# Last block of the query pass worked by halves of channels; key pass begins with the products of the high part of x

**Profiler page.** The page is one execution under the profiler, slowest core; times in us unless marked ns, Lnnn a source line. Parts: engine busy times, 40 slices in busy tenths (PEclk is TensorE's granted clock), DMA queues, the critical chain, the costliest instruction groups (busy, mean ns, idle before and its releaser), DMA issues.

```text
span 784.9 us, 15108 instructions; the slowest of 8 cores (781.3 to 784.9 us)
## 1 busy us (share of the span) xinstructions
PE 700.4 (89%) x5624; PEld 577.2 (74%) x5624; DVE 666.8 (85%) x937; ACT 546.1 (70%) x1126; POOL 465.9 (59%) x272
## 2 busy tenths in 40 slices
PE   1006899999999999999987999999999999999997
PEld 0003799999999999999875777777777777777775
DVE  5876899999999999999988999999997455555555
ACT  0001477777777777777656778887887999999994
POOL 0500699999999999999954334433441445444543
PEclk9556999999999999999999999999999999999999
DMA  8990000000000000000006788778777455655662
GB/s 255 325 328 28 1 3 1 2 1 1 2 2 2 1 1 2 1 2 2 1 28 135 188 172 190 181 186 186 177 182 182 150 191 198 214 193 195 204 212 110
DMA packets 109679, 86.96 MB, mean 111 GB/s; under 512 B 70692, under 2 KB 87976, under 8 KB 109608
## 3 DMA queue, kind: packets, MB, share of 16 engines
q1 hardware_dynamic: 109608, 86.01, 38.8%
HBM read 35.39 MB, written 33.82 MB: 88 GB/s over the span
## 4 chain that ended last, share of the span: by engine, by line
PE 63%; DVE 20%; issue 6%; SPq 5%; DMA 2%; ACT 1%; POOL 1%; DVEq 1%; POOLq 0%; ACTq 0%
PE ps L1312 17%; PE ps L1435 10%; PE ps L1280 8%; PE ps L1484 7%; DVE arena L1064 5%; PE ps L1306 5%; SPq L367 5%; DVE ps L1071 5%; DVE arena L1043 4%; PE ps L1227 4%; PE ps L1265 4%; PE ps L1496 3%; DVE arena L1055 3%; DMA X<-x_in 2%; DVE arena L953 2%
## 5 line engine op out<-in xcount | busy, mean ns | idle before, releaser
L953 DVE TENSOR_TENSOR arena<-ps,arena 128x1536 f32<-128x1536 f32 (+1 forms) x192 | 291.7, 1569 | 4.8 <-PE ps L1306 4.5
L459 POOL TENSOR_TENSOR arena<-arena 128x512 f16<-128x512 f32 x64 | 74.4, 1162 | 118.2 <-DVE arena L1055 118.2
L446 POOL TENSOR_TENSOR place<-arena 128x1536 f32<-128x1536 f32 x32 | 111.0, 3468 | 53.8 <-DVE arena L953 53.7
L469 POOL TENSOR_TENSOR arena<-arena 128x512 f32<-128x512 f32 x64 | 81.4, 1271 | 98.5 <-ACT arena L710 98.5
L1312 PE MATMUL ps<-consts,arena 128*128 128x128 f32 x912 | 115.8, 275 | 1.5 <-DVE arena L953 1.0
L1312 PEld LDWEIGHTS ps<-consts,arena 128*128 128x128 f32 x912 | 100.8, 141 | 14.6 <-ACT X L582 10.8
L446 POOL TENSOR_TENSOR arena<-arena 128x1536 f32<-128x1536 f32 x31 | 107.7, 3475 | 5.4 <-DVE arena L953 5.3
L1415 PE MATMUL ps<-arena 128*128 128x258 f16 x768 | 96.0, 274 | 6.9 <-DVE arena L1077 1.2
L1404 PE MATMUL ps<-wk_parts,arena 128*128 128x256 f16 x768 | 95.7, 275 | 4.4 <-POOL arena L459 4.4
L1415 PEld LDWEIGHTS ps<-arena 128*128 128x128 f16 x768 | 69.0, 96 | 33.7 <-DVE arena L1077 23.0
L1435 PE MATMUL ps<-arena,place 128*128 128x512 f16 x384 | 88.4, 379 | 0.0
(11 more groups left out here) (167 smaller groups left out, 1348.5 us busy)
## 6 DMA issues: line engine op xcount, KB each, us to landing
x_store<-arena SPq DMA_DIRECT2D x64, 256.0 KB, 2.5
arena<-x_store SPq DMA_DIRECT2D x64, 256.0 KB, 3.1
out_dram<-X SPq DMA_DIRECT2D x31, 512.0 KB, 3.0
X<-x_in SPq DMA_DIRECT2D x13, 1024.0 KB, 24.0
X<-x_in SPq DMA_DIRECT2D x6, 512.0 KB, 17.3
arena<-arena SPq DMA_TRANSPOSE x64, 3.1
consts<-consts_in SPq DMA_DIRECT2D x1, 616.0 KB
out_dram<-X SPq DMA_DIRECT2D x2, 256.0 KB, 2.2
```

Source lines behind the costliest of these rows:

```text
L446: nc.gpsimd.tensor_tensor(total, prod[:, rows, 0:KW, :], prod[:, rows, 2 * KW:TAPS, :], ALU.add).then_inc(sum_two, 1)
L459: nc.gpsimd.tensor_tensor(x_parts[:, u % X_SLOTS, 1, :, :, :].rearrange("p t h m -> p (t h m)"), xs[:, u % 2, :, :, :].rearrange("p t h m ...
L469: nc.gpsimd.tensor_tensor(q_sb[:, par, h, :], q_sb[:, par, h, :], q_act[:, par, h, :], ALU.add).then_inc(q_ready, 1)
L953: return nc.vector.tensor_tensor(prod[:, r:r + 2, tap:tap + taps, :].rearrange("p r k (g c) -> p r k g c", c=GC), tap_weights(pair)[:, h, ...
```

**Timings so far.**

| | before |
|---|---|
| time, median of 2 runs | 786.76 us |
| profiled execution, own time | 786.87 us |
| its span (core 6, the slowest of 781.3 to 784.9 us) | 784.9 us |
| busy: TensorE matmul, VectorE, ScalarE, GpSimd | 89%, 85%, 70%, 59% |
| chain that ended last: TensorE, VectorE, issue, rest | 63%, 20%, 6%, 11% |
| clock granted to core 6, mean | 0.967 |

**Task.**

```python
q = softplus(Wq x + bq); k = softplus(Wk x + bk); v = Wv x + bv      # 8 heads of 32 channels
kv = einsum('bpmn,bpcn->bpmc', k, v)                                 # sum over all pixels n
norm = 1.0 / einsum('bpnc,bpc->bpn', q, sum(k, axis=-1) + EPS)
out = einsum('bpnm,bpmc,bpn->bpcn', q, kv, norm)
x = x + out
```

**Change tried.** The first pair of the key pass goes through `k_first`: the eight products with the high part of x are issued once that part is there, and the four with its low part follow, where `k_of` waited for the low part ahead of all twelve. In the query pass the last block (t = 31) is worked by halves of channels from the numerators on, with banks 0 and 1 for the numerators of the first half, 2 and 3 for those of the second, and banks 0 and 1 for the turned result. TensorE's order becomes numerators of the first half, turn of block 30, numerators of the second half, turn of each half. VectorE divides the first half of block 31 before it adds block 30, and one filling product instead of two stands ahead.

```diff
@@ -237,6 +237,7 @@
         Y_BANK, Y2_BANK = 2, 3
         KZ_BANK, KX_BANK = 0, 4
         QZ_BANK, NUM_BANK, OUT_BANK = 0, 2, 6
+        LAST_NUM = (QZ_BANK, NUM_BANK)
         GN_BANK = 0
         FOLD_BANK = 6
         K_BANK = 6
@@ -313,6 +314,8 @@
         ratio_ready = sem("ratio_ready")
         out_mm = sem("out_mm")
         out_ready = sem("out_ready")
+        num_last = sem("num_last")
+        out_last = sem("out_last")
         N_CONST, N_WKQ = 4, 3
         block = ctx.enter_context(nc.Block())
@@ -424,7 +427,7 @@
                     sp.dma_start(out_v[:, :, done], X[:, :, done]).then_inc(out_stored[t % 2], 16)
             for h in range(HALVES):
-                sp.wait_ge(out_ready, NB + h)
+                sp.wait_ge(out_last, h + 1)
                 sp.dma_start(out_v[:, h, PIX - BP:PIX], X[:, h, PIX - BP:PIX]).then_inc(out_stored[1], 16)
             for par in range(2):
@@ -1148,15 +1151,36 @@
                     dve.wait_ge(out_mm, 2 * (t + 1))
                     nc.vector.tensor_tensor(xa, ps[:, OUT_BANK:OUT_BANK + 2, :], xa, ALU.add).then_inc(out_ready, 1)
-                for t in range(NB):
+                for t in range(NB - 1):
                     if t > 0:
                         add_output(t - 1)
                     divide(t, t % 2)
+                def divide_last(h):
+                    dve.wait_ge(num_last, h + 1)
+                    dve.drain()
+                    bank = LAST_NUM[h]
+                    parts = ps[:, bank:bank + 2, 0:2 * NUM_COLS].rearrange("p b (j n) -> p b j n", j=2)
+                    nc.vector.reciprocal(rden[:, :, h, :].rearrange("p (b j) g -> p b j g", j=2), parts[:, :, :, P:NUM_COLS])
+                    dve.drain()
+                    if h == 0:
+                        dve.wait_ge(out_mm, 2 * (NB - 2))
+                    for b in range(2):
+                        chunks = slice(2 * b, 2 * b + 2)
+                        ins = nc.vector.tensor_tensor(ratio[:, 1, chunks, h, :].rearrange("p c (g e) -> p c g e", g=4),
+                                                      parts[:, b, :, 0:P].rearrange("p c (g e) -> p c g e", g=4),
+                                                      rden[:, chunks, h, :].unsqueeze(3).to_broadcast([P, 2, 4, P // 4]), ALU.mult)
+                    ins.then_inc(ratio_ready, 1)
+                divide_last(0)
+                add_output(NB - 2)
+                divide_last(1)
                 for h in range(HALVES):
                     xa = X[:, h, PIX - BP:PIX]
                     dve.wait_ge(out_mm, 2 * (NB - 1) + h + 1)
-                    nc.vector.tensor_tensor(xa, ps[:, OUT_BANK + h, :], xa, ALU.add).then_inc(out_ready, 1)
+                    nc.vector.tensor_tensor(xa, ps[:, QZ_BANK + h, :], xa, ALU.add).then_inc(out_last, 1)
             involution()
             attention()
@@ -1391,6 +1415,19 @@
                 groupnorm_x1(1)
                 keep_busy(Y_BANK, WARM_UP)
+                def k_first():
+                    z = ps[:, KZ_BANK, :].rearrange("p (t m) -> p t m", t=2)
+                    for xp, wp in ((0, 0), (0, 1), (1, 0)):
+                        if wp == 0:
+                            pe.wait_ge((x_high, xs_ready)[xp], 1)
+                        for t in range(2):
+                            for h in range(HALVES):
+                                ins = mm(z[:, t, :], x_parts[:, 0, xp, t, h, :], wk_parts[:, wp, h, :],
+                                         start=((xp, wp, t, h) == (0, 0, 0, 0)), stop=((xp, t, h) == (1, 1, 1)))
+                    ins.then_inc(kz_mm, 1)
                 def k_of(u, par):
                     pe.wait_ge(xs_ready, u + 1)
@@ -1417,7 +1454,8 @@
                                          start=(u == 0 and t == 0 and (kp, xp) == (0, 0)), stop=(u == PAIRS - 1 and t == 1 and kp == 1))
                     ins.then_inc(kx_done, 1)
-                for u in range(PAIRS):
+                k_first()
+                for u in range(1, PAIRS):
                     k_of(u, u % 2)
                     if u >= 3:
                         kx_add(u - 3, (u - 3) % 2)
@@ -1497,6 +1535,22 @@
                                      start=True, stop=True, is_transpose=True)
                         ins.then_inc(out_mm, 1)
+                def numerators_last(h):
+                    pe.wait_ge(q_ready, 2 * NB - 1 + h)
+                    for c in range(BR):
+                        o = c % 2 * NUM_COLS
+                        ins = mm(ps[:, LAST_NUM[h] + c // 2, o:o + NUM_COLS], q_sb[:, 1, h, c * P:(c + 1) * P], kv_w[:, h, :], start=True, stop=True)
+                    ins.then_inc(num_last, 1)
+                def turn_last(h):
+                    pe.wait_ge(ratio_ready, 2 * NB - 1 + h)
+                    for c in range(BR):
+                        ins = mm(ps[:, QZ_BANK + h, c * P:(c + 1) * P], ratio[:, 1, c, h, :], ident,
+                                 start=True, stop=True, is_transpose=True)
+                    ins.then_inc(out_mm, 1)
                 for t in range(NB):
                     par = t % 2
                     if t > 0 and ahead(t, 1):
@@ -1504,12 +1558,19 @@
                         q_of(t + 1, 1 - par, 1)
                     if t == NB - 1:
-                        pe.wait_ge(qz_read, 2 * t + 1)
-                        keep_busy(QZ_BANK, 2)
+                        pe.wait_ge(qz_read, 2 * NB)
+                        keep_busy(QZ_BANK, 1)
+                        numerators_last(0)
+                        turn(t - 1, 1 - par)
+                        pe.wait_ge(ratio_ready, 2 * t)
+                        numerators_last(1)
+                        turn_last(0)
+                        turn_last(1)
+                        return
                     if t > 0:
                         turn(t - 1, 1 - par)
                     numerators(t, par)
-                turn(NB - 1, 1)
             involution()
             attention()
```

**Estimate beforehand.** The key pass was taken as bound by VectorE (busy 10.00 of 10.00 us), the last block as 5.33 us in series. 786.76 - 1.07 (key pass) - 1.0 (last block) = 784.7, rounded to 784.8 us; range 783.3 to 786.6.

**Effect.**

| | before | after |
|---|---|---|
| time, median | 786.45 us (35 runs) | 784.55 us (36 runs) |
| profiled execution, own time | 786.87 us | 784.57 us |
| its slowest core, span | 784.9 us | 782.6 us |

What follows compares the result with a forecast made beforehand.

Steps and rivals of the forecast that it cites:

- The last block: Block 31 at the end of the query pass: by halves, only the second half stays on the path, gaining an estimated 1.0 us.
- the numerators: Block 31, second half: they start about 0.3 us later and take 1.0 us instead of 2.07.
- the multiplications: Block 31 on VectorE: working by halves saves 0.65 of 1.29 us.
- an addition: End of block 31: one addition of 0.65 us goes from the end.
- a second reciprocal, drains and the wait behind block 30's addition: Block 31: costs set against the savings, put at 0.9 us together.
- the turn: Block 31: saves nothing much, since its halves overlapped before.
- The key pass: Its start: first bias moves from 418.42 to about 417.35, and VectorE's gain of 1.07 us reaches the pass's end.
- The argument from the slow rate: Key pass start: first result ready by about 417 even at the slow rate; VectorE's scalings until 417.35 come first.
- The way to end slower: TensorE's clock falls, last products at half rate: up to 3 us, time about 788; chance of over 2% slower 0.01.
- an overstated term: Start of the key pass: the gain of 1.07 us from VectorE's idle time ahead of its first bias.

**Why the sum came out right, and which step was wrong.**

The kernel became faster by 0.23% (ratio 0.9977, 0.9971 to 0.9982), about 1.8 us, where 2.0 were forecast; the time, 784.55 us, lay near the forecast of 784.8. The main cause is the last block by halves: the time from GpSimd's last sum to the last addition fell from 5.38 to 4.31 us on every core. With that part of the change alone the time was 0.9989 of the time before (0.9977 to 1.0001), which by itself is just short of clear; the traces show it on all eight cores. The rest is the start of the key pass, where TensorE's clock no longer falls.

**The last block: the mechanism held, the terms did not all.** The forecast said that only the second half stays on the path and that this gives 1.0 us net; it gave 1.07. That is partly luck. The terms of the forecast add up to 1.17, not 1.0: 0.77 for the numerators (1.07 less a start 0.3 later), 0.65 for the multiplications and 0.65 for an addition, less 0.9 for a second reciprocal, drains and the wait behind block 30's addition.

The traces of core 6 before and core 0 after give 0.84 up to the end of the numerators, 0.53 for the multiplications, 0.60 for the addition and 0.11 between the start of the reciprocal and the first multiplication. Against this stand 0.48 us between the end of the numerators and the reciprocal, most of it because VectorE was in the addition of block 30 until 777.36 and the products were over at 776.94, and 0.53 us for the turn. So what was put at a cost of 0.9 us cost 0.37 (0.48 less 0.11), and the turn made up the difference. The forecast had put the turn at nothing, because its halves had overlapped before. But that is why it costs now. Before, the first half was turned during the second half's multiplications, and TensorE's second half during the first addition, so that only 0.21 us lay between VectorE's multiplications and its additions; after, the second half's turn stands alone and 0.74 us lie there (778.54 to 779.28). The kernel before, on core 6:

```profile
778.87 0.36 DVE L1126 RECIPROCAL rden<-ps 128x32 f32<-128x32 f32 x1 [0.97 <-PE ps L1484]
...
780.14 1.16 PE L1496 MATMUL ps<-consts,arena 128*128 128x128 f32 x8 [1.31 <-DVE arena L1130]
```

With the addition of block 30 moved ahead of the first half's division, the last block took 5.30 to 5.76 us: the gain rests on dividing the first half while the second is still being made.

**The key pass: this is the step that failed.** The forecast read one core, the slowest, saw VectorE idle for 1.07 us ahead of its first bias (the instruction that takes up the first twelve products) until these products were there, and put that down to their late start, so that an earlier start would give 1.07 us at the end of the pass. It named the slow rate of these products, but took it as given. They ran at that rate because the clock had fallen to 1.2 GHz in the 2.71 us without work or just behind them. On two cores of the same execution the clock stayed at 2.4 GHz, and the bias followed the scalings with no idle time at all, late start or not. This is core 0 of the kernel before, and then the granted clock (third number from the end) from the start of the products, on core 0 and on the slowest, core 6:

```profile
413.40 3.10 PE L1404 MATMUL ps<-wk_parts,arena 128*128 128x256 f16 x24 [2.71 <-POOL arena L459]
413.55 1.56 DVE L1043 TENSOR_SCALAR arena<-X,gn_rstd,gn_shift 128x256 f32<-128x256 f32 x2
...
415.03 0.74 DVE L1064 SCALAR_TENSOR_TENSOR arena<-ps,w_scale,bk_all 128x512 f32<-128x512 f32 x1
```

```profile
core 0: us, PE busy (x) PEld busy (x) DVE busy (x) ACT busy (x) POOL busy (x), PEclk, DMA share, GB/s
413.40:415.86 2.46, 2.33 (x20) 1.86 (x21) 2.46 (x5) 0.05 (x1) 1.25 (x1) 1.00 0.51 98
```

```profile
core 6: us, PE busy (x) PEld busy (x) DVE busy (x) ACT busy (x) POOL busy (x), PEclk, DMA share, GB/s
415.64:418.10 2.46, 2.46 (x12) 1.77 (x13) 1.71 (x3) 0.00 (x0) 1.26 (x1) 0.50 0.51 98
```

Counted from the write of `gn_shift`, the bias came at 4.17 us on core 0 and at 5.32 to 5.34 on the three cores at half clock; after the change it comes at 4.17 or 4.18 on all. The gain at the end of the pass is thus 0 to 1.2 us by core, 0.42 in the mean, and not 1.07 on each. Filling the idle time with three unread products, and starting the key products as late as ever, put the bias at 4.17 to 4.19 us on all eight cores. So the late start costs VectorE nothing by itself; the wait needs the fallen clock too.

**The argument from the slow rate held.** The forecast said that the early products would be in time even at the low rate, and that VectorE's scalings would then set the bias. With two filling products taken away from the kernel after, so that TensorE was idle for 2.77 us ahead of its early start, the clock fell on all eight cores (means of 0.50 to 0.66), and the bias still came at 4.17 or 4.18 us. On three of the cores the second bias came 0.3 us later than on the others, which the forecast did not reckon with. The Trainium skill ("TensorE: Matmul & The Clock Gate", section "Wait — 56ns, not 53.3ns?") puts products back to back N / 1.2 GHz apart at the low clock. For 256 columns that is 213 ns, an estimate of 2.56 us for twelve. The trace agrees: on core 1 the twelfth product starts 2.32 us behind the first, 0.21 us a step, and all twelve take 2.74 us from the first start to the last end.

**The way to end slower did not come.** The forecast feared that with one filling product fewer the clock would fall in the last block, and cost up to 3 us. Its clock was 1.00 on core 0 from 773.1 to 780.0 us, and the block took 4.30 to 4.32 us on all cores.

**Why an overstated term still gave nearly the right total.** The time is that of the slowest core, and a core with a fallen clock is more often the slowest, so the fall weighs more than its mean of 0.42 us. In the two profiled executions with the old start, of the kernel before and of the one with the new last block alone, the slowest core (6 and 2) was one whose clock had fallen to half. Two executions make that an argument, not a measurement. The start of the key pass alone measured 0.9995 (0.9985 to 1.0005) and the filling alone 0.9982 (0.9969 to 0.9995), two kernels with nearly the same traces there; by their intervals that is anything from a loss of 0.4 us to a gain of 1.2, and a gain of 0.4 to 2.4 us. The traces, not the times, carry this part.

**What to carry to other kernels.**

Before a wait seen on the slowest core is put down to the order of the work, look at the same instructions on the other cores and at the granted clock beside them: a wait that some cores do not have is not caused by the order alone. Ahead of a stage whose first products are waited for, a few unread products or an earlier first group are two remedies for the same loss: here each brought the first dependent instruction to the same 4.17 us, where the other engine's own work sets it, so their gains should not be added. In a pipeline's last block, splitting the work pays for as much as can be finished while the other half is still being made. It takes back what the halves had overlapped with each other before (0.53 us at the turn here), and the order on the engine that joins the halves decides whether it does.

**What the hardware showed.**

TensorE's clock fell in or behind an idle time of 2.71 us on six of eight cores of one execution (to a mean of 0.50 on three over the next 2.46 us, 0.66 to 0.76 on three), and stayed full on two, with the same instructions at the same distances. On the three at 0.66 to 0.76 it was still full when the products began, and fell about 0.8 to 1.3 us behind their start. After 1.48 us of idleness it was full on all eight cores, in the kernel after and again with the new start alone. The Trainium skill ("TensorE: Matmul & The Clock Gate", section "What's actually happening") says that the number of products at the low clock varies from run to run of one kernel; the traces here show the same between cores of one run.

A shorter idle time is no warrant by itself: in the last block with block 30's addition moved ahead, the last turn took 1.06 to 1.11 us on four cores, at a clock of 0.50 to 0.55 after idle times of 1.44 to 1.46 and of 0.52 or 0.53 us, and 0.65 or 0.66 us at a clock of 1.00 on the other four, on core 0 after 1.47 and 0.53 us.
